# A mixture-of-experts kernel in which VectorE reads a tile's sums one subtraction earlier

## The diff under test

`weigh(u)` ran behind `hidden_lo(i)` of the chunk i = last(u) + 3, and behind whatever else hangs on that chunk. Now, for units 3 to 9, it runs ahead of `hidden_lo(i)` (and ahead of VectorE's own rounding of the chunk where i is 16 or 22, which is a part of `hidden_lo`). With i = 18 it is thereby also ahead of the load of two numbers into VectorE's registers. Unit 2 stays where it was, behind `hidden_lo(12)`, and so do unit 10 (ahead of `hidden_lo(27)`) and unit 11 (behind all chunks). No operation is added or taken away.

```diff
             for i in range(DENSE):
                 hidden_lo(i)
                 for job in side.get(i, []):
                     job()
-            for u in range(HALVES, UNITS - 2):
-                side.setdefault(last(u) + LAG, []).append(lambda u=u: weigh(u))
+            side[last(HALVES) + LAG].append(lambda: weigh(HALVES))
+            ended = {last(u) + LAG: u for u in range(HALVES + 1, UNITS - 1)}
+            ended[CHUNKS - 1] = ended.pop(CHUNKS)
             for i in range(DENSE, CHUNKS):
-                if i == CHUNKS - 1:
-                    weigh(UNITS - 2)
+                if i in ended:
+                    weigh(ended[i])
                 hidden_lo(i)
                 if i == DENSE + 10:
                     dve.wait_ge(numbers_ok, 1)
```

## The program it belongs to

```python
# block 1: B = 8, L = D = 128, E = 4 experts, H = 512, top 2 of 4 by a softmax gate
for e in range(E):
    h = jax.nn.gelu(context_c @ ew1[e] + eb1[e], approximate=True)
    y = h @ ew2[e] + eb2[e]
    out = out + w_be[:, e][:, None, None] * mask[e][None, :, None] * y
shared = jax.nn.gelu(context_c @ sw1 + sb1, approximate=True) @ sw2 + sb2
x = x + out + shared
# block 2: R = 8
h = jax.nn.gelu(c @ W1 + bias1, approximate=False)
w = h @ W2 + bias2                      # a1, b1, a2, b2
mid = x @ base_down + (x @ a2) @ b2     # per batch
mid = jax.nn.gelu(mid, approximate=False)
x = x + x + mid @ base_up + (mid @ b1) @ a1
```

## The kernel as it stood

| | |
|---|---|
| time, median of 3 | 66.72 us (66.69 to 67.24) |
| profiled execution | 67.0 us, span 65.2 us, TensorE's mean granted clock 0.996 |
| PE busy | 60.4 us (93%) |
| VectorE busy | 49.8 us (76%) |
| ScalarE busy | 41.9 us (64%) |
| GpSimd busy | 41.6 us (64%) |
| h_lo subtraction, L1118 | 28 times, mean 686 ns |
| weighing, L1145 | 10 times, 389 to 484 ns |
| GpSimd's addition of half a tile, L515 | 18 times, mean 441 ns |

### Its profile

How to read it: one execution, slowest core, us unless ns; L and a number is a source line. 1 busy time by engine, 2 the same in 40 slices (tenths; PEclk the granted TensorE clock), 3 DMA queues, 4 the chain that set the end, 5 groups by cost and what they waited for, 6 DMA issues and landing times.

```text
span 65.2 us, 1372 instructions
## 1 busy us (share of the span) xinstructions
PE 60.4 (93%) x369; PEld 49.8 (76%) x369; DVE 49.8 (76%) x143; ACT 41.9 (64%) x84; POOL 41.6 (64%) x87
## 2 busy tenths in 40 slices
PE   3999998999998999999999999999999999979930
PEld 3847754758845765768899999999999999949910
DVE  1359989799888987968589999529995798669550
ACT  0932899999950049437766969969869579705500
POOL 6991439699907999999502999898885141720000
PEclk9999999999999999999999999999999999999998
DMA  0899999999996000029999998998000000000063
GB/s 0 231 264 308 312 363 395 449 427 415 396 395 214 3 5 10 0 83 405 415 400 407 410 410 274 405 397 329 23 0 0 0 0 0 5 0 10 0 209 113
DMA packets 5399, 13.82 MB, mean 212 GB/s; under 512 B 648, under 2 KB 1680, under 8 KB 5136
## 3 DMA queue, kind: packets, MB, share of 16 engines
q1 hardware_dynamic: 4800, 12.53, 51.4%
q0 software_dynamic: 288, 1.05, 4.3%
q10 hardware_dynamic: 304, 0.16, 1.0%
HBM read 6.79 MB, written 0.52 MB: 112 GB/s over the span
## 4 chain that ended last, share of the span: by engine, by line
PE 64%; ACT 14%; issue 6%; DVE 5%; POOL 3%; POOLq 2%; DVEq 1%; ACTq 0%
PE Z L680 8%; PE S L764 8%; PE Z L684 8%; PE Z L696 7%; PE Y L627 7%; PE Y L721 6%; ACT Z L589 6%; PE Y L724 6%; PE Y L729 6%; ACT h_hi L583 6%; PE Z L792 3%; POOL acc L515 2%; PE Z L801 2%; ACT w_hi L562 2%; POOLq L483 1%
## 5 line engine op out<-in xcount | busy, mean ns | idle before, releaser
L589 ACT ACTIVATE Z<-Z,cols 128x256 f32<-128x256 f32 (+1 forms) x48 | 21.5, 480 | 11.8 <-PE Z L696 11.8
L1118 DVE TENSOR_TENSOR h_lo<-Z,h_hi 128x512 fp32r<-128x512 f32 x28 | 19.1, 686 | 3.6 <-ACT h_hi L583 3.2
L515 POOL TENSOR_TENSOR acc<-acc,part_sum 128x128 f32 (+1 forms) x18 | 7.9, 441 | 9.5 <-DVE part_sum L1145 7.7
L583 ACT ACTIVATE h_hi<-Z 128x512 fp32r<-128x512 f32 x22 | 13.2, 598 | 0.7
L465 POOL TENSOR_TENSOR w_lo<-w,w_hi 128x512 fp32r<-128x512 f32 x9 | 11.3, 1281 | 2.2 <-DVE w_hi L854 2.2
L721 PE MATMUL Y<-h_hi,w_hi 128*128 128x256 f32 (+1 forms) x24 | 8.9, 384 | 0.0
L496 POOL CAST xg<-xs 128x256 fp32r x20 | 7.2, 400 | 1.9 <-issue 1.9
L764 PE MATMUL S<-W,wide 128*128 128x512 f32 x16 | 7.9, 597 | 0.0
L724 PE MATMUL Y<-h_hi,w_lo 128*128 128x256 f32 (+1 forms) x24 | 7.3, 318 | 0.0
L729 PE MATMUL Y<-h_lo,w_hi 128*128 128x256 f32 (+1 forms) x24 | 6.6, 328 | 0.1
L680 PE MATMUL Z<-xg,w_hi 128*128 128x256 f32 x16 | 5.8, 364 | 0.2 <-POOL xg L496 0.2
(11 more groups left out here) (189 smaller groups left out, 150.1 us busy)
## 6 DMA issues: line engine op xcount, KB each, us to landing
w<-in_w SPq DMA_DIRECT2D x10, 256.0 KB, 5.4
W<-in_W SPq DMA_DIRECT2D x2, 1024.0 KB, 9.6
spare<-w_hi SPq DMA_DIRECT2D x4, 512.0 KB, 3.8
spare<-w_lo SPq DMA_DIRECT2D x4, 512.0 KB, 4.4
w_hi<-in_w POOLq DMA_DIRECT2D x2, 512.0 KB, 8.7
spare_end<-w_hi SPq DMA_DIRECT2D x2, 512.0 KB, 4.8
spare_end<-w_lo SPq DMA_DIRECT2D x2, 512.0 KB, 4.9
xT<-in_xT SPq DMA_DIRECT2D x2, 256.0 KB, 3.7
```

The source lines that it names most:

```text
L583: nc.scalar.activation(h_hi[:, i % NH, :], Z[i % NZ][:], ACT.Copy).then_inc(hi_act, 1)
L589: nc.scalar.activation(z, z, ACT.Gelu_apprx_tanh, bias=bias).then_inc(h_ok, 1)
L1118: nc.vector.tensor_tensor(h_lo[:, s, :], Z[i % NZ][:], h_hi[:, s, :].bitcast(F32), ALU.subtract).then_inc(lo_ok, 1)
```

## Measured

Run time stayed within half a per cent, down by 0.46%.

The kernel after takes 66.53 us (median of 20 runs), the kernel before 66.84 us over the 20 runs timed with it: a ratio of 0.9954, 95% interval [0.9937, 0.997], or 0.31 us less. The profiled execution took 66.75 us, with a span of 64.9 us (before 67.0 and 65.2).

A forecast was written before the change was run, and what follows sets the result against it. Bound by TensorE from chunk 10 to about 55 us, behind that by how the last tiles get into acc. 0.39 and 0.17 make 0.56 us: 66.72 - 0.56 = 66.16, rounded to 66.2 us, range 65.9 to 66.65.

The forecast's parts named there:

- two terms: TensorE about 0.17 us earlier from chunk 18 on, and 0.39 us less waiting before the last addition; together 0.56 us.
- the wait at the end: At the last tile's addition: its 0.43 us wait for GpSimd shrinks by 0.39; it starts near 57.3 instead of 57.83.
- TensorE's 0.17 us: At the Y of chunk 18: unit 5's weighing fits into VectorE's 0.72 us idle time, so TensorE runs about 0.17 us earlier.
- a part of the 0.17 us being lost: Possible give-back after chunk 18: a share of TensorE's 0.17 us may be lost to ScalarE's pace; no size given.
- The forecast's way to the other side: Moved weighings wait for Y or acc before a subtraction TensorE needs soon: a tenth of a microsecond at several tiles, 67.0 us.
- the register load: Behind the subtraction of chunk 18: VectorE's 1.28 us idle time was put down to the register load, not to GpSimd.

## Afterwards

### Why the forecast direction was right and its size was not

**The outcome and its main cause.** The change made the kernel 0.31 us faster (66.84 to 66.53 us, ratio 0.9954, interval [0.9937, 0.997]). The cause is the weighing of one tile, unit 9, the last of the seven that moved and the last but two of all tiles. Before, VectorE weighed it behind the subtraction of chunk 26, at 54.61 us, so GpSimd began its last four additions at 55.24 us, and VectorE's addition of the last tile, ahead of the whole second block, waited 0.43 us for them. With only that weighing moved the kernel took 66.43 us (ratio 0.9937, interval [0.9912, 0.9962]) and gained in the trace the same 0.28 us as the whole change; with the other six moved and this one left behind it took 66.89 us (ratio 1.0027, interval [1.0002, 1.0052]), and a wait of 0.42 us was there again.

**What the forecast had.** It gave 66.2 us, as the sum of two terms: 0.17 us by TensorE running earlier from chunk 18 of 28 on, and 0.39 us by the last addition, which would no longer wait for GpSimd. Together 0.56 us; the trace shows 0.28 us. The measured 66.53 us lies inside the forecast's range of 65.9 to 66.65, but with half of the forecast gain.

**Right: the wait at the end.** The forecast said that the last addition would cease to wait for GpSimd and would then follow the last weighing. That is what the trace shows (last weighing 56.70 to 57.18, last addition at 57.32, GpSimd done at 56.75).

**Mis-sized: what remains of that wait.** The forecast took 0.39 of the 0.43 us, that is, it let the last addition start 0.04 us behind the weighing. It starts 0.14 us behind. The chain after shows what lies between:

```profile
57.20 0.03 issue
57.23 0.05 DVEq L1157
57.27 0.05 issue
```

DVEq is VectorE's queue: line 1157 adds at an address held in a register, and the pieces of the queue and of issue between the two make up the distance. What each of them is for was not measured. So this term is worth 0.43 - 0.14 = 0.29 us, 0.10 less than forecast, and it is the whole gain of 0.28 us in the trace.

**The step that failed: TensorE's 0.17 us would carry to the end.** The forecast saw that TensorE was held up where it opens the Y of chunk 18 (the sums of the tile that takes over unit 5's buffer), which waited for the weighing of unit 5, and rightly saw that this would go. It did not ask what the next gate on TensorE's path was. That is the Z of chunk 22, four chunks on, the first product of unit 9, and so the first to read the tokens of tile 7 (units 2 to 11 are tiles 0 to 9). GpSimd copies these behind its additions of tile 2. It was never idle there but for the 0.19 us between its own two additions, so its copies did not come earlier: they end at 45.02 us, and TensorE, now early, is held up there, with the second matmul 0.17 us late. The forecast did allow for a part of the 0.17 us being lost, but to ScalarE. With the copies put ahead of the additions of tile 2, the changed kernel took 66.41 us, passed both places without a gap and was in the trace 0.19 us shorter than without that (its ratio, 0.993 with an interval of [0.991, 0.9951], overlaps that of the change alone, so this part rests on the traces); the same edit in the kernel before gave 66.79 us, a ratio of 0.9999. Each of the two hid behind the other. Once both are gone the forecast's two terms add up as it meant them, with the sizes measured: 24.33 - 0.29 - 0.17 = 23.87 us from the slot weights' copy to the last addition, and the trace has 23.86. The forecast's way to the other side, weighings that wait in front of a subtraction which TensorE needs soon, leaves nothing to be seen there.

The Trainium skill, "TensorE: Matmul & The Clock Gate", section "Step-by-step: what each phase is for", says that in a run of matmuls the draining of one is overlapped by the filling of the next, and that an isolated one cannot hide it. In the trace of after TensorE started at 45.07 instead of 45.00, only 0.07 us late, but the matmul took 0.39 us instead of 0.28 and the next came 0.17 us late. Whether draining that nothing hides is the reason, no run here shows. The granted clock from 44.0 to 45.5 us is 1.00, the level of 2.4 GHz, so the clock is not the cause.

**Right: the register load.** The profile named a GpSimd addition as what ended VectorE's 1.28 us of idle time behind the subtraction of chunk 18; the forecast put it down to the load of two numbers into registers, which stands there in the program. The addition named was of tile 2, while the weighing waited only for those of tile 0, long done. After the change the weighing is gone from behind that load and with it its wait for GpSimd, and 1.27 us of idle time stand there all the same, now with a TensorE matmul as their named releaser, though the inputs of the cast that follows had been ready for 1.2 us. No run took the load out; it is what is left in that place of the program. The Trainium skill, "DMA: Bandwidth & Descriptors", section "Latency and other measured facts", gives a floor of about 600 ns for a `tensor_load`. The idle time measured here, with two values loaded, is 1.27 us, above that floor. The load costs nothing once no weighing stands behind it: with the copies early as well, the load is still there and TensorE runs through that stretch without a gap.

**The base.** The forecast subtracted from 66.72 us, the median of three runs; twenty runs gave 66.84. Its sum of 66.16 us lies 0.37 us below the measured 66.53: 0.12 us of that is the base (66.84 - 66.72) and 0.25 us the gain (0.56 - 0.31).

### What to carry to other kernels

Where a hold-up on the bottleneck engine goes away, look for the next gate behind it and for how much slack that has: here the one was 0.17 us and the other, 0.8 us on, took all of it back, and in the traces only both together paid. When a wait ends, the gain is less than the whole wait: the operation now follows the next thing that it needs, here 0.14 us behind it, so that 0.29 of 0.43 us were won. A move of many equal operations can owe its gain to the last one alone; try that one by itself.

### What the runs showed that was not expected

- A gate that opens slightly late costs TensorE more than it is late. At the Z of chunk 22 the matmul started 0.07 us late and what follows came 0.17 us late; at the Y of chunk 18 before, 0.09 us and 0.17 us.
- The first 8 us differ from run to run by more than this change is worth: the GELU of chunk 0 started at 7.35 us in one trace and at 7.88 in another, with the same program up to there. Spans of single traces don't measure an effect of 0.3 us; stretches from a common operation do, to about 0.01 us here (24.33, 24.34 and 24.33 us in the three kernels without the gain).
